# Graph network on one core: the engines' steps in the two attention passes are shifted against each other

**Profile.** The page is one execution under the profiler, slowest core; times in us unless marked ns, Lnnn a source line. Parts: engine busy times, 40 slices in busy tenths (PEclk is TensorE's granted clock), DMA queues, the critical chain, the costliest instruction groups (busy, mean ns, idle before and its releaser), DMA issues.

```text
span 5804.2 us, 57697 instructions
## 1 busy us (share of the span) xinstructions
PE 3228.5 (56%) x17853; PEld 2785.6 (48%) x17853; DVE 2541.6 (44%) x5832; ACT 546.8 (9%) x1141; POOL 3304.0 (57%) x3283
## 2 busy tenths in 40 slices
PE   6633333333785333333346777888864566666666
PEld 5533333333682222232235666666753555555555
DVE  7722222222662111111124555555553666667675
ACT  2200010100001000000001111111111111111111
POOL 2266666666104666666645666666624666666661
PEclk6576666666896555555556666666666888888887
DMA  3311111111553111111111111111102222222221
GB/s 110 125 46 46 44 43 43 43 43 44 182 194 118 46 47 45 47 46 47 46 44 39 47 47 45 47 47 46 47 23 74 84 80 82 80 81 80 80 84 37
DMA packets 162116, 377.36 MB, mean 65 GB/s; under 512 B 59963, under 2 KB 72132, under 8 KB 160892
## 3 DMA queue, kind: packets, MB, share of 16 engines
q0 software_dynamic: 118656, 276.72, 16.5%
q1 hardware_dynamic: 38706, 94.06, 4.5%
q10 hardware_dynamic: 4474, 2.92, 0.2%
HBM read 292.49 MB, written 83.61 MB: 65 GB/s over the span
## 4 chain that ended last, share of the span: by engine, by line
PE 33%; another core or an unknown queue 22%; issue 20%; DVE 19%; DVEq 2%; DMA 2%; POOL 1%; ACTq 0%; ACT 0%; POOLq 0%; SPq 0%
PE banks L823 6%; PE banks L1006 6%; PE banks L799 5%; PE banks L979 3%; PE banks L783 3%; PE banks L789 2%; DVE work L1604 2%; DVE work L1601 2%; PE banks L953 2%; DVE work L1161 2%; DVEq L1025 2%; DVE arena L1067 2%; DVE arena L1034 1%; PE banks L772 1%
## 5 line engine op out<-in xcount | busy, mean ns | idle before, releaser
L599 POOL DMA_INDIRECT work<-rel_table,idx_b x808 | 787.5, 975 | 682.3 <-DMA rel_table<-work 325.1
L613 POOL DMA_INDIRECT work<-kv_table,idx_a x808 | 825.1, 1021 | 556.0 <-PE banks L789 247.2
L613 POOL DMA_INDIRECT work<-gat_table,idx_a x808 | 822.0, 1017 | 477.8 <-issue 222.0
L583 POOL DMA_INDIRECT msgs<-work,idx_a x808 | 807.7, 1000 | 434.6 <-issue 230.6
L1006 PE MATMUL banks<-work,arena 128*128 128x128 f32 x1616 | 409.6, 371 | 750.8 <-issue 695.2
L1006 PEld LDWEIGHTS banks<-work,arena 128*128 128x128 f32 x1616 | 334.1, 270 | 826.6 <-issue 826.0
L799 PE MATMUL banks<-work,arena 128*128 128x136 f32 x3264 | 643.2, 358 | 57.5 <-DVE work L1161 45.8
L799 PEld LDWEIGHTS banks<-work,arena 128*128 128x128 f32 x3264 | 584.1, 259 | 128.7 <-issue 113.8
L943 PE MATMUL banks<-ident_w,arena 128*128 128x128 f32 x824 | 186.6, 369 | 755.8 <-DVE arena L1034 523.0
L1559 DVE TENSOR_TENSOR arena<-iota,dst_local 128x512 f32<-128x512 f32 x202 | 136.2, 695 | 986.5 <-remote 804.7
L1450 DVE TENSOR_TENSOR work<-banks,arena 128x512 f32<-128x512 f32 x204 | 140.8, 690 | 919.8 <-remote 772.5
(11 more groups left out here) (297 smaller groups left out, 4506.8 us busy)
## 6 DMA issues: line engine op xcount, KB each, us to landing
work<-msgs SPq DMA_DIRECT2D x101, 516.0 KB, 4.6
msgs<-work,idx_a POOLq DMA_INDIRECT x808
work<-rel_table,idx_b POOLq DMA_INDIRECT x808
work<-gat_table,idx_a POOLq DMA_INDIRECT x808
work<-kv_table,idx_a POOLq DMA_INDIRECT x808
rel_table<-work SPq DMA_DIRECT2D x25, 512.0 KB, 2.6
attr<-in_edge_attr SPq DMA_DIRECT2D x50, 250.0 KB
rec<-work SPq DMA_DIRECT2D x1, 6400.0 KB, 18.5
```

The lines of the kernel that those rows point to most:

```text
L583: nc.gpsimd.indirect_dma_start(msgs, bass.IndirectOffsetOnAxis(ap=idx_a[:, t:t + 1], axis=0), msg_ring[:, t % SPAN, :], None, bounds_check ...
L599: nc.gpsimd.indirect_dma_start(row_ring[:, t % SPAN, :], None, rel_table, bass.IndirectOffsetOnAxis(ap=idx_b[:, t:t + 1], axis=0)).then_in ...
L613: nc.gpsimd.indirect_dma_start(ring[:, t % SPAN, :], None, table, bass.IndirectOffsetOnAxis(ap=idx_a[:, t:t + 1], axis=0)).then_inc(quad_i ...
```

**Timings so far.**

| what | value |
|---|---|
| median of 3 runs | 5755.76 us (5731.12 to 5798.65) |
| profiled execution, own time | 5805.98 us |
| profiled execution, span | 5804.2 us |
| mean granted TensorE clock | 0.681 of full speed |
| gathers of pass 2, first to last start | 3006.3 to 4253.1 us |
| gathers of pass 3, first to last start | 4373.4 to 5702.5 us |

**Task.**

```
# layer 2 (8 heads of 16 features)
alpha = sum(x[src] * a_src) + sum(x[dst] * a_dst)          # per edge and head
alpha = where(alpha >= 0, alpha, 0.2 * alpha)
m     = maximum(segment_max(alpha, dst), 0)
w     = exp(alpha - m[dst]);  out = segment_sum(w * x[src], dst) / segment_sum(w, dst)
# layer 3
Q, K, V = h @ Wq + bq, h @ Wk + bk, h @ Wv + bv
s   = sum(Q[dst] * K[src]) * HD**-0.5 + (edge_features @ We + be)
w   = exp(s - segment_max(s, dst)[dst])
out = (segment_sum(w * V[src], dst) / segment_sum(w, dst)) @ Wo + bo
```

**Change tried.** GpSimd's gathers and SP's transfers are not changed. The numbers of quads that the semaphores count are adapted. The core of the diff:

```diff
+                def body(i, k, q, linking):          # TensorE
+                    done = at_chunk[ph] + i
+                    if linking and k == 0:
+                        pe.wait_ge(quad_rdy, at_quad[ph] + min(q, NQ_FULL))
+                        pe.wait_ge(diff_rdy, done - 1)
+                        nc.tensor.transpose(turn_bank[:, 0:P], sc_ring[:, (i - 1) % CHUNKS, :], ident).then_inc(sc_turned, 1)
+                    if q + 2 < NQ_FULL:
+                        turn(q + 2)
+                    if q + 1 < NQ_FULL:
+                        if k == 3:
+                            held["blocks"] = blocks_of(ENG.PE, 0, QUAD * (q + 1), BODY)
+                        at = QUAD * ((k + 1) % 4)
+                        fetch(q + 1, held["blocks"][at:at + QUAD])
+                    if 0 <= q - 8 < NQ_FULL:
+                        if k == 0:
+                            held["places"] = blocks_of(ENG.PE, 64, QUAD * (q - 8), BODY, QUAD - 1)
+                        sum_quad(q - 8, held["places"][QUAD * k:QUAD * k + QUAD])
...
+                def body(i, k, q, linking):          # VectorE
+                    if q + 3 < NQ_FULL:
+                        if q + 3 >= QUADS:
+                            dve.wait_ge(agg, at_agg[ph] + QUAD * (q + 4 - QUADS))
+                        hot(q + 3)
+                    if 0 <= q - 9 < NQ_FULL:
+                        if k == 1:
+                            held["bases"] = blocks_of(ENG.DVE, 96, (i - 2) * (QUAD + 1), QUAD, NBX - QUAD)
+                            if i > 2:
+                                dve.wait_ge(scaled, at_scaled[ph] + 2 * (i - 2))
+                        add_quad(q - 9, held["bases"][(k - 1) % 4])
+                    if k == 0 and i > 2:
+                        scale_first(i - 2, blocks_of(ENG.DVE, 96, (i - 3) * (QUAD + 1) + QUAD, 1)[0])
+                    if 0 <= q - 8 < NQ_FULL:
+                        dve.wait_ge(ex_rdy, at_chunk[ph] + i - 1)
...
+                    if q < NQ_FULL:
+                        dve.wait_ge(got, at_got[ph] + q + 1)
+                        dve.wait_ge(quad_in[q % QUADS], 16 * QUAD * (at_in[ph] * quad_turns[q % QUADS] + q // QUADS + 1))
+                        score(q, sc_ring[:, i % CHUNKS, QUAD * HEADS * k:QUAD * HEADS * (k + 1)])
+                    if linking:
+                        pieces[k](i - 1)
```

More of the change, by code:

```diff
@@ L407, in wait_if, with steps @@
                 engine.wait_ge(semaphore, value)
-        def slots(body):
+        def steps(body):
             for i in range(BODIES + 2):
-                body(i // CHUNKS, i % CHUNKS, i < BODIES, 0 < i <= BODIES, i > 1)
+                for k in range(4):
+                    body(i, k, 4 * i + k, 0 < i <= BODIES)
         def field_out(copy, engine, i):
@@ L666, in soft_out, with turn_out @@
                 ph = f"{n}"
[L668 to L687, removed]
+                def turn_out(q):
+                    act.wait_ge(tr_done, at_turn[ph] + q + 1)
+                    nc.scalar.activation(oht_ring[:, q % 2, :, :], psT[:, q % 2, :, :], ACT.Copy).then_inc(oht_rdy, 1)
+                def body(i, k, q, linking):
+                    done = at_chunk[ph] + i
+                    if linking and k == 3:
+                        act.wait_ge(diff_turned, done)
+                        nc.scalar.activation(ex((i - 1) % CHUNKS),
+                                             link_bank[:, 64:64 + P].rearrange("p (t h) -> p t h", h=HEADS),
+                                             ACT.Exp, scale=-1.0).then_inc(ex_rdy, 1)
+                    if q + 2 < NQ_FULL:
+                        turn_out(q + 2)
+                    if linking and k == 2:
+                        act.wait_ge(diff_rdy, done)
+                        nc.scalar.activation(rescale[:, 1:2], rescale[:, 0:1], ACT.Exp, scale=-1.0)\
+                            .then_inc(rescale_exp, 1)
+                turn_out(0)
+                turn_out(1)
+                steps(body)
             std(1)
@@ L778, in soft_pass, with turn, fetch @@
                 ph = f"{n}"
-                def turn(q, r):
-                    pe.wait_ge(oh_rdy, q + (at_oh[ph] + 1))
+                def turn(q):
+                    pe.wait_ge(oh_rdy, at_oh[ph] + q + 1)
                     for j in range(QUAD):
-                        ins = nc.tensor.transpose(psT[:, r % 2, j, :], span_oh[:, r % QUADS, j, :], ident)
+                        ins = nc.tensor.transpose(psT[:, q % 2, j, :], span_oh[:, q % QUADS, j, :], ident)
                     ins.then_inc(tr_done, 1)
+                def fetch(q, blocks):
+                    pe.wait_ge(oht_rdy, at_oht[ph] + q + 1)
+                    pe.wait_ge(quad_rdy, at_quad[ph] + q - 1)
+                    for j in range(QUAD):
+                        ins = nc.tensor.matmul(psG[:, q % 2, j, 0:width], oht_ring[:, q % 2, j, :], rows(blocks[j]),
+                                               start=True, stop=True)
+                    ins.then_inc(got, 1)
                 def zero_sums(first):
@@ L791, in zero_sums, with sum_quad @@
                     return ins
-                def sum_quad(q, r, slots_of):
-                    pe.wait_ge(added, q * QUAD + at_added[ph])
+                def sum_quad(q, places):
+                    pe.wait_ge(added, at_added[ph] + QUAD * q)
                     zero_sums(True)
-                    pe.wait_ge(wgt_rdy, q + (NQ * (n - 2) + 1))
+                    pe.wait_ge(wgt_rdy, NQ_FULL * (n - 2) + q + 1)
                     for j in range(QUAD):
[L799 to L848, removed]
@@ L852, in zero_blocks @@
+                turn(0)
+                turn(1)
+                fetch(0, held["blocks"][0:QUAD])
+                steps(body)
             def zero_blocks(first):
@@ L1097, in carries, with shifts @@
                     ins.then_inc(carry_rdy, 1)
-                def shifts(ch, c):
+                def shifts(ch):
                     dve.wait_ge(carry_mm, ch + (at_chunk[ph] + 1))
@@ L1176, in soft_pass @@
                 V.memset(carry[:, :], -BIG)
                 drain()
-                hot(0, 0)
-                hot(1, 1)
-                slots(body)
-                dve.wait_ge(added, at_added[ph] + T)
+                for q in range(3):
+                    hot(q)
+                steps(body)
+                dve.wait_ge(added, at_added[ph] + T_FULL)
             def shares(eps_op, f0):
```

111 lines of the change are left out of this document (56 added, 55 removed).

**Effect.** Change in run time: -3.0%.

The changed kernel takes 5598.04 us (median of 4 runs, 5584.6 to 5605.76), the kernel before 5775.32 us in runs beside it: a ratio of 0.9699, 95% interval 0.963 to 0.9769, so 177 us or 3.0% faster. The profiled execution took 5594.9 us, against 5805.98 before. The forecast was 5550 us in a range of 5430 to 5735.

A forecast was written before the change was run, and what follows sets the result against it. Pass 3 was taken as bound by PE and DVE waiting for each other, pass 2 mostly by PE; gains of 125 (pass 3), 65 (pass 2) and 17 us (padding), together 207, took 5756 to 5550 us, range 5430 to 5735.

The forecast's parts named there:

- Its likeliest case: Whole kernel: the forecast of 5550 us itself, with an own range of 5460 to 5660 us and chance 0.58.
- fetch ahead and moved loads: PE's fetch issued one quad ahead and its register loads moved: 105 us gained in pass 3, 45 in pass 2.
- DVE's order: DVE's load of four bases moved behind the one-hot: 20 us gained in pass 3 and 20 in pass 2.
- the add: DVE's add placed behind the one-hot: priced at 0, with bounds of 0 and 40 us in both passes.
- the padding: Two padding quads less: two steps of 4.25 us at the ends of two passes, 17 us gained.
- so POOL doesn't cut the sum: Check of gains against POOL: steps of 5.9 us in pass 3 over POOL's 5.4, 5.7 in pass 2 next to 5.6.
- by the two engines waiting for each other within a step: Pass 3: PE and DVE waiting for each other hold the 6.5 us step, neither POOL (5.4) nor DVE (4.8).
- caused by the register loads: Pass 3: some 48 of DVE's 88 fetch waits, at chunk starts, come from PE's register loads, 105 of 130.6 us.
- Signs named in advance: Profile: pass 3 fetch wait under 20 us, turn wait under 0.6 us a chunk, POOL's PE wait about 120 us.
- POOL becomes the bound: Rival: all POOL's waits for PE go, except about 65 us at pass starts; 330 us gained, 5426 us, chance 0.13.
- The saved waits come back under another name: Rival: DVE's saved waits return as unnamed ones in pass 3; about 45 us gained, 5710 us, chance 0.20.
- Slower: the clock falls: Rival: PE's granted clock falls to 0.65 in pass 3 and 0.55 in pass 2; 5839 us, chance 0.09.

The follow-up runs named there:

- old_order_no_pad: The kernel before with all engines in the old order and only the two padding quads left out of both passes: 5780.19 us, ratio 1.0003.
- light_work: The changed kernel with all gathers, but only one of four tiles turned, fetched and summed on PE, and one-hot made and weighted on DVE: 5492.1 us, 0.9494.
- three_gathers: The changed kernel with three of the four gathers of each quad in both passes: 5197.21 us, ratio 0.8995.

**Why the prediction was right.**

**Its likeliest case came true, and its terms add up.** By the runs with four gathers: fetch ahead and moved loads, forecast at 105 + 45 = 150 us, gave 123 to 136; DVE's order, forecast at 20 + 20, gave 46, with the add (priced at 0) in it; the padding, forecast at 17, gave 5. Together that is 174 to 187 us (177 by the medians of the first runs), where 207 were forecast. By passes the fit is looser: pass 3 gave 120 us for 125, but pass 2 only 36 for 65, and the two stretches behind the gathers 44 for 17. Of these 44 us 33 came with the padding alone, in one execution whose whole did not gain them. The last steps of pass 2, sums and adds, now run at 3.03 us, not 4.25. It is the clock: eight sums take 1.19 us there and 2.17 us before (at 4310.21), at a granted clock of 0.94 (4206 to 4244) against 0.50 (4300 to 4314). In old_order_no_pad a last step with sums of 1.19 us takes 3.04 us as well (4283.22 to 4286.26).

```profile
4219.35 0.72 DVE L1151 TENSOR_TENSOR acc<-acc,banks 128x544 f32 x1
...
4220.82 1.19 PE L809 MATMUL banks<-work,arena 128*128 128x136 f32 x8 [0.29 <-DVE work L1173]
...
4222.38 0.72 DVE L1151 TENSOR_TENSOR acc<-acc,banks 128x544 f32 x1 [1.04 <-PE banks L799]
```

**What was mis-sized: the gathers' part.** The step "so POOL doesn't cut the sum", with POOL at 5.4 us a quad in pass 3 and 5.6 in pass 2, is the one that failed. I had added up busy, issue and the unnamed waits of a stretch in which POOL was often held by PE, and taken that for its need. With three quarters of PE's turns, fetches and sums gone, and of DVE's one-hots and weights, the passes still take 5.77 us a quad; the unnamed waits alone are 0.85 there, where rows 4 gave 50.6/190 = 0.27. The changed kernel (5.99) sits 0.22 us above this. What this hid is seen with three gathers: there the fetch and the loads give some 260 us where I had 150, and the two orders are 280 to 307 us apart where four gathers leave 177. So two errors worked against each other: the order can give more than I had summed, and four gathers a quad cut it. That the total came out near 207 us is partly luck. The sentence that pass 3 was held "by the two engines waiting for each other within a step" was half of it: a gather less takes 129 us from pass 3 in the old order as well.

**The cause of pass 3's stall was half right.** The fetch one quad ahead took the wait off DVE, as forecast. But I wrote that 105 us were "caused by the register loads", from 48 waits of 2.1 us or more at the starts of chunks. In the trace of before only 35 of the 88 waits for L823 stand at the starts of chunks, together 84.7 us, and 24 of these are 2.1 us or more; the other 46 us of the 130.6, not 25, stand in other steps. The single row of 2.13 us was no measure of them. In the new order neither the loads' place nor their absence matters. Whether they alone made the old stall was not tried in the old order.

**Signs named in advance.** L1607 waits for the fetch: gone (forecast under 20 us). L821: no idle time before it (under 0.6 us a chunk). DVE's wait for the sums moved to the one-hot: 82.7 us, near the 50 to 80, but with 123.1 unnamed beside it. POOL's wait for PE: 59.6 us instead of about 120, the first sign that its side had been sized wrong. Adds at 5.8 and 5.95 us (5.7 and 5.9); 404 adds. The clock moved by 0.03 in both passes.

**The rivals.** *POOL becomes the bound* was nearer in its mechanism, that the gathers set the pace, and wrong in its price: its 5426 us took the unnamed waits as fixed, and even the light kernel takes 5492. Nor is POOL a bound in the sense that others wait for its data; what goes by the number of gathers is DVE's wait for PE's sums. The gathers' pace was met at a clock of 0.68 in pass 2. *The saved waits come back under another name* happened in part. On POOL the unnamed waits in pass 3 grew by 52 us, while its waits for PE fell by 188. DVE's, on which the rival rested, stayed as they were (124.1 and 123.1 us), but at the one-hot, which waits for no landing; with three gathers they are gone in pass 3. So they did keep a pace that goes by the gathers, and weren't landings. *Slower: the clock falls* did not happen.

**The clock.** The granted clock rose from 0.65 to 0.68 and from 0.82 to 0.85. With three gathers it is 0.76 and 0.93, and in light_work, where PE is busy 593 of 1166 us, it stays at 0.50, the 1.2 GHz level, for both passes. The Trainium skill ("TensorE: Matmul & The Clock Gate", HAM oscillation) says that gaps between bursts of matmuls throw the clock back; from kernel to kernel the runs agree with it. Within each of them pass 2, where PE is fuller, still has the lower clock, which that rule doesn't explain.

**What to carry to other kernels.**

Before an order is improved, ask how fast the whole would go with the feeding engine as it is and the others' work light, and measure it by taking that work away, not by adding up the feeding engine's rows in a stretch where it was held: its unnamed waits grow when the named ones go. When two different stages end at the same time per step after a change, look for what they have in common. In this kernel three quarters of PE's turns, fetches and sums, and of DVE's one-hots and weights, were worth 106 us of 5598 while 808 gathers a pass stayed; a quarter fewer gather instructions, with their rows left out, was worth 400.

**What was unexpected of the hardware.**

**A price for each gather, whatever it carries.** A gather of 128 rows takes 944 ns and 0.30 us of issue, one of 64 rows 912 ns; the whole didn't get faster by half of the bytes. The Trainium skill ("DMA: Bandwidth & Descriptors", Anatomy of one DMA — SWDGE) counts descriptor generation as small, with the cost in bytes and in the completion. Here no run shows a cost by bytes: DMA is busy only 30% of the time in pass 3, and no score waits for a landing in its steady part. What shows is the 1.25 us that each gather takes on POOL, and the pauses below.

**Pauses that hit three engines at once.** 808 x 1.25 = 1010 us would be POOL's pass; it takes 1165 at best. The rest are pauses at which DVE, ScalarE and POOL all go on within 0.3 us of each other (0.45 us at 5017.21 in the changed kernel), mostly one to several us after PE's records show the work done that they wait for. The timeline of light_work at one of them (L677 reads what L847 wrote, L671 what L784 wrote; L1073 and L614 wait for a sum that ended at 4752.4):

```profile
4751.76 0.66 PE L799 MATMUL banks<-nil 128*128 128x272 bf16 x2
...
4753.23 0.14 DVE L1123 TENSOR_TENSOR arena<-arena 8x1 f32<-8x1 f32 x1
4753.40 0.20 ACT L684 ACTIVATE arena<-arena 8x1 f32<-8x1 f32 x1 [1.72 <-issue]
...
4753.43 0.47 PE L847 MATMUL banks<-ident_w,arena 128*128 128x128 f32 x1 [1.01 <-issue]
...
4753.69 0.42 PE L784 MATMUL banks<-ident_w,arena 128*128 128x128 f32 x1
4754.25 0.95 POOL L614 DMA_INDIRECT work<-kv_table,idx_a  x1 [0.30 <-issue]
...
4755.01 0.79 PE L792 MATMUL banks<-nodes,attr 128*128 x2 [0.89 <-issue]
4757.56 0.29 DVE L1073 TENSOR_TENSOR arena<-iota,dst_local 128x128 f32<-128x128 f32 x1 [4.18 <-remote]
4757.59 0.28 ACT L677 ACTIVATE work<-banks 128x128 f32<-128x128 f32 x1 [3.98 <-remote]
4757.76 0.59 ACT L671 ACTIVATE attr<-banks 128x512 f32<-128x512 f32 x1
...
4757.79 0.94 POOL L614 DMA_INDIRECT work<-kv_table,idx_a  x1 [2.60 <-remote]
```

There most come after 17.4 us, that is 12 gathers (4740.31, 4757.79, 4775.17), some after 16 gathers; in the changed kernel most after 11.9 us, 8 gathers (5017.21, 5029.13, 5040.99), some after 12. POOL waits only at the head of a quad, so for it the spacing is in whole quads. DVE's signals aren't late in this stretch: L684 and L847 start within 0.1 us of the end of L1123, for which they wait. DMA moves nothing in the last 1.2 us of the pause (4756.5 to 4757.7: share 0.00). With three gathers a quad they are nearly gone. The gathers of the changed kernel in pass 2 had 90.0 us of them, those of three_gathers 14.4:

```profile
L614 POOL DMA_INDIRECT work<-gat_table,idx_a x557 | 586.3, 1053 | 327.5 <-PE banks L799 176.8 <-issue 136.3 <-remote 14.4
```

So what PE signals seems to reach the others late when POOL has issued 8 to 12 gathers back to back (10 to 15 us); POOL, who waits for such a signal before it writes over a quad's rows, pays for it too. That is a reading of the rows: PE's ends are modelled, and a stall inside PE's own work would look the same. No run here tells the two apart, and what ends a pause stays open; so does whether a gather's price is POOL's own or that of something behind it.
